# SyncE issues both stacks' loads behind the last heads and numerators; the ranks are counted two steps later

## The edit

The loads of `q_stack` move from ScalarE's program (issued in its unit `g` = 1, `k` = 4) to SyncE's, directly in front of the loads of `k_stack`, behind the store of the last heads and the loads of denominators and numerators. TensorE counts the ranks at (2, 1) instead of (1, 9), two units later, and VectorE's `rank` moves from (2, 0) to (2, 1).

```diff
@@ SyncE, step(b) @@
                     store_heads(prev, 3)
                     load_heads(prev)
                 if far.exists:
+                    load_stack(far, 0)
                     load_stack(far, 1)
@@ TensorE, small(b, g, k) @@
-                if (g, k) == (1, 9) and done.exists:
+                if (g, k) == (2, 1) and done.exists:
                     count_ranks(done)
@@ ScalarE @@
-            def load_stack(b, w):
-
-                parts, stack = parts_dram[w][b.buf], (q_stack, k_stack)[w][b.buf]
-                act.wait_ge(s_pst[w][b.buf], PARTS * 16 * (b.round + 1))
-                act.wait_ge(s_zero[b.buf], 1)
-                wait(act, s_sc, exps(b.plus(-STACK), QUADS - 1, EB - 1))
-                for e in range(2):
-                    src = parts.rearrange("n d h t -> (n d) h t")[:, G * e:G * (e + 1)]
-                    act.dma_start(stack[HALF * e:HALF * e + MAX_ROW], src).then_inc(s_stk[b.buf], 16)
-
...
-                        if (g, k) == (1, 4) and far.exists:
-                            load_stack(far, 0)
@@ VectorE, step(b) @@
-                        if (g, m) == (2, 0) and done.exists:
+                        if (g, m) == (2, 1) and done.exists:
                             rank(done)
-                        if (g, m) == (2, 1) and done.exists:
                             place_rows(done)
                             place_shares(done)
```

## The program it belongs to

```python
# x: (16, 512, 128), H = 16 heads of D = 8, L = 64
Q = (x @ Wq.T).reshape(b, t, h, d)
latent_k, latent_v = x @ Wk_down.T, x @ Wv_down.T
q_lat = einsum('bthd,hdl->bthl', Q, q_to_latent)
logits = where(causal, einsum('bthl,bsl->bhts', q_lat, latent_k) / sqrt(l), -1e30)
ctx = einsum('bhts,bsl->bhtl', softmax(logits), latent_v)
x = layernorm(x + einsum('bhtl,hld->bthd', ctx, v_up).reshape(b, t, h * d) @ Wout.T)
# experts: 8, each silu(x @ w1) * (x @ w3) @ w2 with width 256
top_logits, sel = top_k(x @ w_gate, 2)
out = layernorm(x + sum over the 2 chosen experts of softmax(top_logits) * y_expert(x))
```

## Where the time went without the edit

| what | before |
| --- | --- |
| time, median of 3 | 1059.53 us |
| the profiled execution | 1059.52 us, its span 1057.8 us |
| TensorE (PE) busy | 891.6 us (84%) |
| VectorE (DVE) busy | 727.5 us (69%) |
| ScalarE (ACT) busy | 601.5 us (57%) |
| chain that ended last | PE 47%, DMA 20%, DVE 9%, ACT 8% |
| of it, `k_stack<-parts_k` | 10% |
| of it, `heads<-heads_out` | 6% |
| q_stack loads on ScalarE's queue, line 977 | 32 issues, median 398 ns |
| k_stack loads on SyncE's queue, issue to landing | 6.8 us median |

### One profiled run, no edit

How to read it: one execution, slowest core, us unless ns; L and a number is a source line. 1 busy time by engine, 2 the same in 40 slices (tenths; PEclk the granted TensorE clock), 3 DMA queues, 4 the chain that set the end, 5 groups by cost and what they waited for, 6 DMA issues and landing times.

```text
span 1057.8 us, 23501 instructions
## 1 busy us (share of the span) xinstructions
PE 891.6 (84%) x7527; PEld 453.5 (43%) x7527; DVE 727.5 (69%) x1827; ACT 601.5 (57%) x1357; POOL 546.9 (52%) x714
## 2 busy tenths in 40 slices
PE   3568989888889888888888989889799989999980
PEld 1223334434344343443434434332266656666550
DVE  2666678788887787877878788764256546555993
ACT  1116657566666575665756657565455645555577
POOL 3103334664645545556455564563555577657763
PEclk9958889889899898998989989895699999999995
DMA  4435359364554544535546445221422223324666
GB/s 117 116 65 123 97 125 267 115 146 130 129 136 128 127 127 128 147 123 121 148 113 149 121 116 145 73 71 38 122 73 65 79 83 98 89 79 128 182 172 179
DMA packets 123447, 126.71 MB, mean 120 GB/s; under 512 B 22941, under 2 KB 103331, under 8 KB 120257
## 3 DMA queue, kind: packets, MB, share of 16 engines
q1 hardware_dynamic: 112576, 95.69, 33.1%
q10 hardware_dynamic: 2048, 12.58, 6.2%
q0 software_dynamic: 8704, 16.93, 4.9%
HBM read 59.66 MB, written 65.75 MB: 119 GB/s over the span
## 4 chain that ended last, share of the span: by engine, by line
PE 47%; DMA 20%; DVE 9%; ACT 8%; issue 6%; POOL 5%; SPq 4%; ACTq 0%; POOLq 0%; DVEq 0%
DMA k_stack<-parts_k 10%; PE attn L798 9%; PE maxs L921 9%; DMA heads<-heads_out 6%; PE maxs L746 5%; PE score L939 5%; PE score L721 4%; ACT probs L1005 4%; DVE part_max L1219 4%; PE misc L863 4%; PE maxs L932 2%; PE misc L841 2%; DMA parts_k<-k_parts 1%; PE misc L867 1%; POOL k_parts L626 1%
## 5 line engine op out<-in xcount | busy, mean ns | idle before, releaser
L1005 ACT ACTIVATE probs<-score 128x512 f32<-128x512 f32 x640 | 363.3, 599 | 264.3 <-PE score L721 261.7
L1219 DVE TENSOR_REDUCE part_max<-maxs 128x8 f32<-128x1024 f32 x320 | 385.9, 1217 | 156.6 <-PE maxs L773 154.9
L617 POOL TENSOR_SCALAR_AFFINE_SELECT probs<-probs 128x512 f32<-128x512 f32 (+1 forms) x320 | 175.7, 549 | 334.9 <-ACT probs L1005 333.8
L721 PE MATMUL score<-q_stack,k_stack 51*128 51x512 bf16 (+3 forms) x1024 | 260.4, 326 | 19.7 <-ACT probs L1005 12.6
L746 PE MATMUL maxs<-k_stack,q_stack 48*128 48x512 bf16 (+3 forms) x1024 | 229.8, 329 | 53.1 <-DMA k_stack<-parts_k 37.3
L798 PE MATMUL attn<-probs,v_aug 128*32 128x512 f32 (+3 forms) x2048 | 220.2, 507 | 2.0 <-POOL probs L617 1.5
L686 POOL DMA_INDIRECT expert_results<-q_stack,res_to x144 | 141.3, 981 | 95.9 <-issue 48.1
L746 PEld LDWEIGHTS maxs<-k_stack,q_stack 48*128 48x128 bf16 x1024 | 74.5, 98 | 221.6 <-issue 117.3
L771 PE MATMUL maxs<-ahead,rows_of 64*128 64x256 bf16 (+1 forms) x640 | 162.0, 273 | 0.0
L921 PE MATMUL maxs<-w,k_stack 128*128 x288 | 151.8, 609 | 0.6 <-ACT k_stack L1057 0.5
L660 POOL DMA_INDIRECT expert_rows<-image,row_i x128 | 126.4, 988 | 26.2 <-issue 25.0
(11 more groups left out here) (163 smaller groups left out, 1052.8 us busy)
## 6 DMA issues: line engine op xcount, KB each, us to landing
heads<-heads_out SPq DMA_DIRECT2D x64, 256.0 KB, 3.2
q_stack<-parts_q ACTq DMA_DIRECT2D x32, 384.0 KB, 5.8
k_stack<-parts_k SPq DMA_DIRECT2D x32, 384.0 KB, 6.8
rows<-expert_rows SPq DMA_DIRECT2D x144, 65.0 KB
probs<-expert_results SPq DMA_DIRECT2D x32, 256.0 KB, 3.5
parts_q<-q_parts SPq DMA_DIRECT2D x16, 384.0 KB, 2.5
parts_k<-k_parts SPq DMA_DIRECT2D x16, 384.0 KB, 2.5
x<-_attn_hidden_states_dram SPq DMA_DIRECT2D x16, 256.0 KB, 3.1
```

What stands on the lines that cost most here:

```text
L617: pool.affine_select(out=blocks, in_=blocks, compare_op=ALU.is_ge, fill=0.0, base=0, pattern=pattern, channel_multiplier=-1).then_inc(s_tr ...
L721: return pe.matmul(bank[:, c0:c0 + T - P * j], ks[lo:lo + R, HP * g + pr, P * j:P * j + P], qs[lo:lo + R, HP * g + pr, P * j:T], start=sta ...
L1005: act.activation(probs[:, g % 2, k, :], score[:, k % 2], ACT.Exp).then_inc(s_exp, 1)
L1219: dve.tensor_reduce(part_max[:, kind, :, at:at + 4], maxs[:, (g * MB + m) % 2].rearrange("p c (i t) -> p c i t", t=P), AX.X, ALU.max)\
```

## A guess before measuring

In 14 of 16 batches the last k_stack load's landing was taken to bound TensorE (37.3 us idle). About +3 us from the loads and 3 us granted back about cancel: 1060 us, range 1042 to 1078 us.

## Measured

New time over old: 1.0075, so slower.

| | before | after |
| --- | --- | --- |
| time, median | 1058.38 us (8 runs, 1052.19 to 1060.48) | 1065.37 us (8 runs, 1058.96 to 1070.69) |
| ratio | | 1.0075, 95% interval 1.0039 to 1.0111 |
| the profiled execution, its span | 1059.52 us, 1057.8 us | 1058.96 us, 1057.2 us |
| granted TensorE clock in it | 0.903 | 0.918 |
| TensorE busy | 891.6 us | 876.9 us |

The kernel became 0.75% slower by this ratio; the medians lie 7 us (0.66%) apart. The profiled execution after is the fastest of its eight, at a granted clock of 0.918, so its span can't show the loss: from the first score of batch 0 to that of batch 15 both profiles took 640.6 us. What can be compared is the order of events inside a step.

What follows compares the result with a forecast made beforehand.

Steps and rivals of the forecast that it cites:

- The collision is removed: Attention steps, SyncE's queue: q_stack loads no longer run beside the last heads' store, so heads land up to 3.7 us earlier.
- The rival that the stores of the bf16 parts ahead of it hold the heads' store: Heads' store stays slow; 2 us regained instead of 3.7, k_stack 1.9 us later in some 14 batches, 1086 us; no own chance.
- The q_stack transfers stand in front of k_stack: Second burst of each batch: 3.9 us of q_stack transfer now stand directly in front of the k_stack load.
- The sum was -3.7 + 3.9 = +0.2 us a batch: Heads landing earlier against q_stack transfer before k_stack: +0.2 us per batch, about +3 us over 16, if engines are full.
- The way to a faster end: Second burst: engines not full, q_stack loads hide beside the numerators, 1 to 1.5 us a batch back; no own chance.
- The ranks and ScalarE give about 3 us back: ScalarE's two issues and TensorE's 9.5 us marks wait mostly bring earlier arrival at k_stack; 3 us granted where that wait is short.

## Looking back

### Why the prediction held in its range, and where it was wrong

I forecast 1060 us, no change, with 1042 to 1078 as the range; measured were 1065.37 us, 0.75% slower. The range held it, but at 1.7% to either side it would have held a change of either sign, so that says little for the mechanism; the stated time was 5 us too low, and slower by over 0.5%, which came true, was given 0.33.

**The main cause of the outcome.** In each step TensorE's first row maxima of the next-but-one batch start at the later of two moments: the landing of the last load of `q_stack` and `k_stack`, and TensorE's own arrival. Counted from the issue of the last heads' store, the change moved the landing from 15.61 to 16.22 us and the arrival from 13.94 to 15.42 us, so the start from 15.66 to 16.38 us: 0.72 us a batch in the mean of 13, 9.4 us in all, where 7 us (4 to 12 by the interval) were measured. Counted from the step's first score the start moved by 0.59 us, 7.7 us in all. With the loads' move alone the kernel was at a ratio of 1.0053, with the ranks' move alone at 1.0050, with both at 1.0075. The sum, 1.0103, lies inside the interval of the last, so the times can't tell whether the two add; the starts can. Alone the moves delay the start behind the store by 0.68 and 0.34 us, together by 0.72, because both delays meet at this one gate.

The other changed kernels bear this out. Against the kernel before, counted from the step's first score, the start was later by 1.48 us where ScalarE issued the `q_stack` loads late (ratio 1.0126), by 1.02 us where SyncE issued them early (1.0065), by 0.73 us with the loads' move alone, by 0.43 us with the ranks' move alone, and by 0.38 and 0.22 us with TensorE's and VectorE's half of it (1.0029 and 1.0025). Later starts went with longer times, apart from the whole change, whose 1.0075 stands above that of two kernels that start later. Thirteen times the largest delays, 19 and 13 us, is more than the 13 and 7 to 8 us lost, so not all of a late start is lost time.

**The collision is removed: right.** I expected the heads' store to come down from 6.9 us to its median, up to 3.7 us saved. From its issue to SyncE's next step it fell from 6.5 to 2.65 us, 3.9 us saved. The rival that the stores of the bf16 parts ahead of it hold the heads' store is refuted by this; its price, 1086 us, also lay outside my own range.

**The q_stack transfers stand in front of k_stack: right in kind, too small in size.** The sum was -3.7 + 3.9 = +0.2 us a batch; it is +0.6. Of the 3.9 us saved, 1.3 us went to SyncE's two q_stack issues ahead of k_stack, and from k_stack's issue to its landing it took 3.3 us longer (10.06 instead of 6.78 us behind the end of its second issue). The 3.9 us were the engines' time for the q_stack loads beside other traffic; in front of k_stack they lengthened the burst by 4.3 us (the 8 KB packets of k_stack stood from 9.3 to 14.9 us before, those of both stacks stand from 5.65 to 15.5 us after), while it began 3.6 us earlier. That the issue slots are not the deeper reason is shown by the kernel in which ScalarE issued the loads at that moment from its own queue: k_stack was issued 1.3 us earlier than in the changed kernel and landed 0.8 us later, at a ratio of 1.0126. The way to a faster end that I named, q_stack hidden beside the numerators, did not come about: the burst was nearly full (8.6 of 9.9 us by its 8 KB packets alone).

**The ranks and ScalarE give about 3 us back: wrong, also in sign.** This is the step that failed. I took the 9.5 us for which TensorE had waited for the chosen marks as time to be gained, and said that TensorE would at most arrive earlier. It arrives 1.5 us later. The wait before was harmless: VectorE, which sets the pace there, ran three row maxima back to back behind the marks. One such maximum reads a buffer that TensorE fills in two halves. Before, the first half was already filled while VectorE made the marks, and the count and the second half passed beside a running maximum. Two units later the count follows the first half of a buffer that VectorE has only just freed, so both halves and the count must pass beside one running maximum, and VectorE's idle time for maxima in that stretch rose from 0.22 to 1.43 us a batch. TensorE's wait for maxima rose from 13.0 to 30.0 us in the trace. Moving TensorE's count alone already brought the arrival to 14.97 us, moving VectorE's operations alone only to 14.00. The arrivals show this step wrong in sign; how many microseconds of the kernel's time it carries is less sure, as follows.

**What stays open.** The granted clock moves the time of one and the same kernel. Of the 28 runs of the kernel before that stood beside the loads alone and the ranks alone, 27 spread from 1049.48 to 1065.07 us (the other took 1067.87), and over these 0.01 more of the mean granted clock went with 2.9 us less; over the 19 that stood beside the two halves of the ranks' move it was only 1.0 us less. The loads alone ran at a mean clock of 0.912 and the kernel before beside it at 0.914, so that loss is hardly the clock's. The ranks alone and the whole change ran at 0.904 each, so by these two slopes (an estimate) 1 to 3 us of what each lost go with the clock. For the whole change that leaves 4 to 6 of the 7 us. For the ranks alone the ratio gives 5 us and the medians 3 us, and the delay of the start, 0.34 us in 13 batches, 4.4 us; so the cost of the ranks' move may be small. Whether the later count lowers the clock or only coincides with it was not tried.

A rival of the ranks' half also stands. TensorE's wait for GpSimd's `headsT` (the normalized heads, later in the step) rose from 4.0 to 14.3 us with the whole change and to 13.4 us with the ranks alone, but only to 4.4 us with the loads alone. It was not isolated, and its size would be enough to carry the ranks' cost by itself. The two halves of the ranks' move, with `headsT` waits of 9.5 us (TensorE's) and 8.8 us (VectorE's), had ratios whose intervals reach below 1 (0.9996 and 0.9995), so no time shows which half costs.

### What to carry to other kernels

A transfer that leaves a crowded stretch is only a gain if the stretch it enters has idle DMA engines: add up the engines' time on both sides of the gate. Here neither another queue (last landing at 17.00 instead of 16.22 us) nor issuing `k_stack` earlier made it smaller. Before moving a small operation off a wait, ask which engine sets the pace there; here an idle moment of TensorE was free, and the same count after the pacing engine had freed its buffer was not. Where two paths meet at one wait, measure both arrivals, because a delay of the one can hide a delay of the other (0.68 and 0.34 us alone, 0.72 together).

### What was not expected of the hardware

Serving two loads from two queues at once was slower for both than serving them behind each other: the median from issue to landing was 7.4 and 10.5 us for `q_stack` and `k_stack` with two queues and 6.4 and 9.7 us with one, and the last landing came 17.00 us after the issue of the last heads' store instead of 16.22 us. An 8 KB packet took 776 ns instead of 719 ns, though 749 ns in another kernel with one queue. Also, one and the same program part seems to differ by about 2 us between executions: the first batch's maxima start at 32.3 us in the profile of the kernel before and between 33.9 and 34.9 us in the seven others, three of which load that batch exactly as the kernel before does.
